# Score matmuls on 32 rows a tile, masks and indices turned on TensorE, new load order, merged score units, maxima split on GpSimd

## What was changed

The score matmuls of blocks S and C, and the matmul that adds the maxima in every softmax block, take all 32 rows of a row group. The query transpose writes each value twice (rows 16 to 31 repeat rows 0 to 15), the keys of block C are loaded twice into a wider KP in four transfers in place of one, and the exponential's scale is halved (0.25 to 0.125). The mask bias of block 0 also uses 32 rows, 31 of which hold zero. In blocks 0 and C a unit of S covers both query tiles in a full bank, so there are two units where there were four, and M reduces 128x960 elements at a time. X moves from VectorE to GpSimd with the same four operations. The mask and the index are loaded once for both slots in long rows and turned on TensorE by a new step marksT; the loads one byte or one index at a time are gone, as is step rows1. The weights of block 0 are loaded by SyncE in a new order, in between the samples' data, and no longer by ScalarE. ORDER and TURNS are new throughout; step shape comes after the first score units.

```diff
     "S": (4, "d"), "S3": (2, "d"), "OTT": (1, "d"), "OUT": (1, "d"), "qk": (1, "d"), "qc": (1, "d"), "k3": (1, "d"),
-    "f2": (1, "d"), "OUT3": (1, "d"),
+    "f2": (1, "d"), "marksT": (1, "d"), "OUT3": (1, "d"),
...
-    "cnorm.0.0 cscale.0.0 xnorm.0.0 cT.0.0 xscale.0.0 k.0.0 km.0.0 xT.0.0 masks.0.0 v.0.0 q.0.0 shape.0.0 "
-    "shift.C.0 S.0.0 M.0.0 S.0.1 S.0.2 M.0.1 load.C.0 M.0.2 S.0.3 X.0.0 NT.0.0 kv1.1.0 M.0.3 ST.0.0 rows1.0.0 "
...
+    "cnorm.0.0 cscale.0.0 xnorm.0.0 xscale.0.0 cT.0.0 xT.0.0 masks.0.0 k.0.0 km.0.0 q.0.0 marksT.0.0 v.0.0 S.0.0 "
+    "S.0.1 M.0.0 M.0.1 load.C.0 X.0.0 X.0.1 shape.0.0 shift.C.0 NT.0.0 ST.0.0 NT.0.1 kv1.1.0 PV.0.0 ST.0.1 "
+    "kvout.1.0 gather.1.0 OTT.0.0 PV.0.1 OTT.0.1 ONT.0.0 OUT.0.0 gather.1.1 outnorm.0.0 xnorm.1.0 xT.1.0 q1.1.0 "
...
+            def load(part, name):
+
+                at, width = offsets[name]
+                sp.dma_start(W[:, at:at + width], wall[:, at:at + width]).then_inc(weights_in[part], 16)
+
             for s in range(B):
                 sp.dma_start(CX[s][:, :], ctx[s]).then_inc(ctx_loaded[s], 16)
-            for s in range(B):
-                sp.dma_start(X[s][:, :, :], x[s].rearrange("(t p) c -> p t c", p=P)).then_inc(x_loaded[s], 16)
-            for s in range(B):
-                sp.dma_start(MROW[s][:, :], mask[s:s + 1, :].to_broadcast([P, C])).then_inc(marks_loaded[s], 16)
-                sp.dma_start(MCOL[s][:, :], mask[s:s + 1, :].rearrange("a n -> n a")).then_inc(marks_loaded[s], 16)
-            for s in range(B):
-                sp.dma_start(IDX[s][:, :], idx[s:s + 1, :].rearrange("a (t p) -> p (a t)", p=P),
-                             allow_slow_non_contiguous=True).then_inc(idx_loaded[s], 16)
+            sp.dma_start(X[0][:, :, :], x[0].rearrange("(t p) c -> p t c", p=P)).then_inc(x_loaded[0], 16)
+            load("k0", "k0")
+            sp.dma_start(X[1][:, :, :], x[1].rearrange("(t p) c -> p t c", p=P)).then_inc(x_loaded[1], 16)
+            load("q0", "q0")
+            sp.wait_ge(marks_cleared, 1)
+            sp.dma_start(MROW[0:P:32, :], mask.rearrange("(a s) n -> a (s n)", a=1).to_broadcast([4, B * C])).then_inc(marks_loaded, 16)
+            sp.dma_start(IDX[:, :], idx.rearrange("s (t p) -> (s t) p", p=P)).then_inc(idx_loaded, 16)
+            load("v0", "v0")
             sp.dma_start(ROWS8[:, :], rows).then_inc(rows8_in, 16)
-            for blk in ("1", "S"):
-                at, width = block_at[blk], dict(BLOCK_WIDTHS)[blk]
-                sp.dma_start(W[:, at:at + width], wall[:, at:at + width]).then_inc(weights_in[blk], 16)
+            for blk in ("1", "0", "S"):
+                if blk == "0":
+                    load("0", "o0")
+                else:
+                    at, width = block_at[blk], dict(BLOCK_WIDTHS)[blk]
+                    sp.dma_start(W[:, at:at + width], wall[:, at:at + width]).then_inc(weights_in[blk], 16)
...
                     sp.wait_ge(gathered[s], 1)
                     sp.wait_ge(ctx_out[s], 32)
-                    sp.dma_start(KP[s].rearrange("p (h d) -> p h d", d=HD), by_position(s, 3, C))\
-                      .then_inc(ckv_in[s], 16)
+                    for m in range(2):
+                        for r in range(2):
+                            sp.dma_start(KP[s].rearrange("p (m k r d) -> p m r k d", m=2, k=8, r=2)[:, m, r],
+                                         by_position(s, 3, C).rearrange("n (k m) d -> n m k d", m=2)[:, m]).then_inc(ckv_in[s], 16)
                     sp.dma_start(VA[s][0:C, :, 0:HD], by_position(s, 4, C)).then_inc(ckv_in[s], 16)
...
+                if st.name == "X":
+
+                    gp.wait_ge(d_empty[s], cleared("S", blk, 2 * i + 1 if blk == "S" else i, s))
+                    top = MX[s][:, i, :, :].rearrange("p q (j m) -> p q j m", j=4)
+                    rest = MXR[s][:, :, :].rearrange("p q (j m) -> p q j m", j=4)
+                    part = MXB[s][:, i, :, :].rearrange("p q (j r) -> p q j r", j=4)
+                    gp.tensor_copy(part[:, :, :, 0:2], top).then_inc(var_ready, 1)
+                    gp.wait_ge(var_ready, sums[0] + 1)
+                    gp.tensor_tensor(rest, top, part[:, :, :, 0:2], ALU.subtract).then_inc(var_ready, 1)
+                    gp.wait_ge(var_ready, sums[0] + 2)
+                    gp.tensor_copy(part[:, :, :, 2:4], rest).then_inc(var_ready, 1)
+                    gp.wait_ge(var_ready, sums[0] + 3)
+                    sums[0] += 3
+                    gp.tensor_tensor(part[:, :, :, 4:6], rest, part[:, :, :, 2:4], ALU.subtract).then_inc(max_split[s], 1)
...
-            for name, part in (("k0", "k0"), ("q0", "q0"), ("v0", "v0"), ("o0", "0")):
-                at, width = offsets[name]
-                act.dma_start(W[:, at:at + width], wall[:, at:at + width]).then_inc(weights_in[part], 16)
...
-                                           scale=0.25).then_inc(a_empty[s], 1)
+                                           scale=0.125).then_inc(a_empty[s], 1)
...
             dve.memset(ZEROS[:, :], 0.0).then_inc(zeros_ready, 1)
-            dve.memset(ONEB[:, :], 1.0).then_inc(selectors, 1)
+            dve.memset(MROW[:, :], 0).then_inc(marks_cleared, 1)
+            dve.memset(ONEB[:, :], 0.0).then_inc(selectors, 1)
             for s in range(2):
                 dve.memset(VA[s][:, :, :], 0.0).then_inc(values_padded[s], 1)
                 dve.memset(MXB[s][:, :, :, :], 0.0).then_inc(selectors, 1)
+            dve.wait_ge(selectors, 3)
+            for j in range(4):
+                dve.memset(ONEB[32 * j:32 * j + 1, :], 1.0).then_inc(selectors, 1)
...
                 if st.name == "masks":
 
-
-                    dve.wait_ge(marks_loaded[s], 32)
-                    dve.tensor_scalar(BIAS[s][:, :], MROW[s][:, :], -1.0, BIG, ALU.add, ALU.mult)
-                    dve.tensor_scalar(MBIAS[s][:, :], MCOL[s][:, :], -1.0, BIG, ALU.add, ALU.mult)
-                    dve.tensor_copy(MASK[s][:, :], MCOL[s][:, :]).then_inc(masks_ready[s], 1)
+                    dve.wait_ge(marks_loaded, 16)
+                    dve.tensor_scalar(BIAS[:, :, :].rearrange("p s n -> p (s n)"), MROW[:, :], -1.0, BIG, ALU.add, ALU.mult)
+                    dve.tensor_copy(MARKS[:, :], MROW[0:1, :]).then_inc(marks_ready, 1)
+                    dve.wait_ge(idx_loaded, 16)
+                    dve.tensor_scalar(NEAR[:, :], IDX[:, :], -2.0, float(C + 1), ALU.max, ALU.min).then_inc(marks_ready, 1)
+                if st.name == "marksT":
+
+                    b = bank(st)
+                    dve.tensor_scalar(MBIAS[:, :], b[0:C, 4:6], -1.0, BIG, ALU.add, ALU.mult)
+                    dve.tensor_copy(MASK[:, :], b[0:C, 4:6]).then_inc(masks_ready, 1)
+                    for t in range(B):
+                        ins = dve.tensor_scalar(ROW1[t][:, :], b[:, 2 * t:2 * t + 2], float(2 + FIRST_ROW[t]), None, ALU.add)
+                    ins.then_inc(d_empty[s], 1)
...
                 if st.name == "M":
 
-                    p, qt = i // 2, i % 2
-                    n = P * (1 + qt) if blk == "S" else C
                     x = AT["S", blk, i, s]
                     for e in range(2):
                         dve.wait_ge(d_full[s], x.full + 1 + e)
-                        src = PS[s][:, x.banks[2 * e]:x.banks[2 * e] + 2, 0:2 * n].rearrange("p a (m n) -> p a m n", m=2)
-                        dve.tensor_reduce(MX[s][:, p, qt, 4 * e:4 * e + 4].rearrange("p (a m) -> p a m", a=2), src, AX.X,
-                                          ALU.max, negate=True).then_inc(d_empty[s], 1)
-                if st.name == "X":
-
-                    dve.wait_ge(d_empty[s], cleared("S", blk, 2 * i + 1, s))
-                    top = MX[s][:, i, :, :].rearrange("p q (j m) -> p q j m", j=4)
-                    rest = MXR[s][:, :, :].rearrange("p q (j m) -> p q j m", j=4)
-                    part = MXB[s][:, i, :, :].rearrange("p q (j r) -> p q j r", j=4)
-                    own(dve.tensor_copy(part[:, :, :, 0:2], top))
-                    own(dve.tensor_tensor(rest, top, part[:, :, :, 0:2], ALU.subtract))
-                    own(dve.tensor_copy(part[:, :, :, 2:4], rest))
-                    dve.tensor_tensor(part[:, :, :, 4:6], rest, part[:, :, :, 2:4], ALU.subtract).then_inc(max_split[s], 1)
+                        b = PS[s][:, x.banks[2 * e]:x.banks[2 * e] + 2, :]
+                        if blk == "S":
+                            p, qt = i // 2, i % 2
+                            n = P * (1 + qt)
+                            dst = MX[s][:, p, qt, 4 * e:4 * e + 4].rearrange("p (a m) -> p a m", a=2)
+                            src = b[:, :, 0:2 * n].rearrange("p a (m n) -> p a m n", m=2)
+                        else:
+                            dst = MX[s][:, i, :, 4 * e:4 * e + 4].rearrange("p q (a m) -> p a q m", a=2)
+                            src = b[:, :, 0:4 * C].rearrange("p a (q m n) -> p a q m n", q=2, m=2)
+                        dve.tensor_reduce(dst, src, AX.X, ALU.max, negate=True).then_inc(d_empty[s], 1)
...
```

(162 more changed lines are left out.)

## The computation

```python
# x (2,256,256), ctx (2,120,256), idx (2,256), mask (2,120); 16 heads of width 16
x = rmsnorm(x + softmax(mask, (rms(x)@Wq)(rms(ctx)@Wk)^T / 4) (rms(ctx)@Wv) @ Wo)     # block "0"
w = relu(q k^T / 4)**2 where |context row - idx| <= 1                                # block "1"
x = x + (w / sum(w)) v @ Wo
x = ln(x + causal_attention(x @ w_qkv.T) @ w_sa_out.T)                               # block "S"
x = ln(x + softmax(q(x) k(ctx)^T / 4) v(ctx) @ w_ca_out.T)                           # block "C"
x = ln(x + relu(x @ w_ff1.T + b1) @ w_ff2.T + b2)                                    # block "F"
out = ln(x + softmax((x@W_Q)(ctx@W_K)^T / 8)(ctx@W_V) @ W_O)                         # block "3", heads of width 64
```

## Baseline

| quantity | value |
|---|---|
| time, median of 3 runs | 289.81 us (289.46 to 290.57) |
| profiled execution | 289.52 us |
| span of its slowest core (core 1) | 287.5 us |
| spans of the 8 cores | 277.4 to 287.5 us |
| mean granted TensorE clock of core 1 | 0.933 of full speed |
| PE busy | 246.0 us (86%) x2010 |
| DVE busy | 150.5 us (52%) x337 |
| ACT busy | 110.2 us (38%) x225 |
| POOL busy | 55.0 us (19%) x79 |
| chain that ended last | PE 68%; DVE 8%; DMA 8%; ACT 7%; issue 4% |

### Its profile

The page is one execution under the profiler, slowest core; times in us unless marked ns, Lnnn a source line. Parts: engine busy times, 40 slices in busy tenths (PEclk is TensorE's granted clock), DMA queues, the critical chain, the costliest instruction groups (busy, mean ns, idle before and its releaser), DMA issues.

```text
span 287.5 us, 5005 instructions; the slowest of 8 cores (277.4 to 287.5 us)
## 1 busy us (share of the span) xinstructions
PE 246.0 (86%) x2010; PEld 178.1 (62%) x2010; DVE 150.5 (52%) x337; ACT 110.2 (38%) x225; POOL 55.0 (19%) x79
## 2 busy tenths in 40 slices
PE   1478898888999889899967988977999999999993
PEld 0465445466785466556755464555888878877872
DVE  3011861338997978610378870147103369996136
ACT  4563028656212001457331127422450134788210
POOL 5110100235000000000027000003600115576302
PEclk9997699999999999779999965599999999999999
DMA  6347149493000013869000060000000000000002
GB/s 159 111 140 247 55 129 372 155 354 111 2 0 0 2 36 56 197 60 196 3 1 0 16 278 2 0 2 0 1 2 0 0 0 3 0 2 2 0 0 73
DMA packets 23348, 19.92 MB, mean 69 GB/s; under 512 B 17894, under 2 KB 20302, under 8 KB 22046
## 3 DMA queue, kind: packets, MB, share of 16 engines
q1 hardware_dynamic: 22030, 15.40, 18.9%
q0 software_dynamic: 576, 3.15, 3.1%
q10 hardware_dynamic: 720, 1.06, 1.4%
HBM read 16.52 MB, written 3.09 MB: 68 GB/s over the span
## 4 chain that ended last, share of the span: by engine, by line
PE 68%; DVE 8%; DMA 8%; ACT 7%; issue 4%; SPq 3%; POOL 1%; POOLq 0%; DVEq 0%
PE PS L982 36%; PE PS L1189 5%; DMA ROWS<-rows 5%; PE PS L1139 4%; PE PS L1237 3%; PE PS L1154 3%; DMA W<-wall 3%; PE PS L1212 3%; PE PS L1203 3%; ACT PT L717 2%; DVE XN L964 2%; PE PS L1246 2%; PE PS L1030 2%; PE PS L1177 2%; PE PS L1232 1%
## 5 line engine op out<-in xcount | busy, mean ns | idle before, releaser
L841 DVE TENSOR_REDUCE MX<-PS 128x4 f32<-128x480 f32 (+2 forms) x48 | 33.3, 747 | 16.0 <-PE PS L1116 9.3
L561 POOL TENSOR_TENSOR RSTD<-VAR,NHALF 128x2 f32<-128x2 f32 (+1 forms) x10 | 9.1, 909 | 156.7 <-DVE VAR L954 156.7
L982 PE MATMUL PS<-W,XT 128*128 128x256 f32 (+1 forms) x128 | 34.7, 415 | 3.9 <-ACT XT L664 1.6
L982 PE MATMUL PS<-XT,W 128*128 128x256 f32 x144 | 34.8, 397 | 1.2 <-issue 1.2
L982 PEld LDWEIGHTS PS<-XT,W 128*128 128x128 f32 x144 | 28.3, 200 | 5.6 <-issue 1.4
L982 PEld LDWEIGHTS PS<-W,XT 128*128 128x128 f32 x128 | 23.1, 190 | 11.3 <-issue 3.2
L982 PE MATMUL PS<-W,WIDE 128*128 128x256 f32 x128 | 28.7, 381 | 0.7 <-ACT WIDE L701 0.7
L982 PEld LDWEIGHTS PS<-W,WIDE 128*128 128x128 f32 x128 | 23.9, 190 | 4.6 <-ACT WIDE L701 1.2
L910 DVE TENSOR_SCALAR SUM<-PS 128x16 f32<-128x16 f32 x12 | 2.1, 172 | 46.2 <-PE PS L1246 46.2
L1189 PE MATMUL PS<-U 16*128 16x128 f32 (+3 forms) x256 | 21.2, 456 | 1.3 <-ACT MXT L705 1.1
L982 PE MATMUL PS<-W,CT 128*120 128x256 f32 (+1 forms) x48 | 20.4, 560 | 0.2 <-DMA W<-wall 0.2
(11 more groups left out here) (154 smaller groups left out, 406.2 us busy)
## 6 DMA issues: line engine op xcount, KB each, us to landing
W<-wall SPq DMA_DIRECT2D x9, 1024.0 KB, 8.1
scratch<-WIDE SPq DMA_DIRECT2D x6, 240.0 KB, 7.2
W<-wall ACTq DMA_DIRECT2D x4, 256.0 KB, 8.2
ROW<-rows SPq DMA_DIRECT2D x1, 1024.0 KB, 11.0
X<-x SPq DMA_DIRECT2D x2, 256.0 KB, 8.0
scratch<-WIDE SPq DMA_DIRECT2D x2, 256.0 KB, 2.6
VS<-scratch SPq DMA_DIRECT2D x4, 128.0 KB, 5.2
out<-XN SPq DMA_DIRECT2D x4, 128.0 KB, 1.7
```

Of the source, the lines that this page charges most:

```text
L561: gp.tensor_tensor(RSTD[s][:, part], VAR[s][:, part], NHALF[:, part], ALU.pow).then_inc(rstd_ready[s], 1)
L841: dve.tensor_reduce(MX[s][:, p, qt, 4 * e:4 * e + 4].rearrange("p (a m) -> p a m", a=2), src, AX.X, ALU.max, negate=True).then_inc(d_empty ...
L982: ins = pe.matmul(out, lhs[k], rhs[k], start=(k == 0), stop=(k == len(lhs) - 1))
```

## A guess before measuring

The prediction took the kernel as bound by TensorE for most of its span, in three stretches at half clock. It wrote 289.8 - 8 - 5 - 2 + 3 = 275.8 us and predicted 275.5 us, range 267 to 285 us.

## On the chip

Run time went down by 7.9%.

| | before | after |
|---|---|---|
| time, median of 4 runs | 289.63 us (287.94 to 290.57) | 266.82 us (264.48 to 268.29) |
| ratio | 1 | 0.9211 (95% interval 0.9131 to 0.929) |
| profiled span, slowest core | 287.5 us | 264.9 us |
| spans of the cores | 277.4 to 287.5 us | 260.8 to 264.9 us |
| PE busy | 246.0 us | 231.2 us |

The change takes 22.8 us off.

The account below looks back on a forecast made before the run.

Parts of the forecast that it names:

- Filled rows and the granted clock: Blocks S and C: half-clock stretches come from matmuls using 16, 6 or few rows of a group; filling them gives 8 us.
- the rival by which the clock doesn't follow rows: Also half the start's 7 us lost, half of twelve splits on the chain: 292.3 us; slower by over 0.5%: chance 0.05.
- The start gives 7 us: Start of block 0: 5 us from scores no longer waiting for the gain table, 2 us from the dense step at 0.50.
- The merged units count zero: Block C: merged units save VectorE overhead but overlap less, counted as zero.
- The split of the maxima on GpSimd costs 3 us: Four small GpSimd operations in series take 1 us with waits, twelve times, perhaps a third on the chain: 3 us lost.

## Review

### Why the time came out below the range

**Outcome.** The change took 22.8 us off (289.63 to 266.82 us, ratio 0.9211). The forecast was 275.5 us with 267 as the lower end of the range. The main single cause is the filled rows: alone they gave 8.0 us on the kernel before, and taken back alone they cost the changed kernel 12.9 us. TensorE's mean granted clock on the slowest core went from 0.933 to 0.973 with them alone, and from 0.982 to 0.926 with them alone taken back; the kernel before had 0.51 from 168 to 188 us, in the attention on the context. The other large parts are the new order of the steps, the move of the maxima's split from VectorE to GpSimd, and the new start. Built up on the kernel before, and counted by ratios to it:

| step | ratio | us of 289.6 |
|---|---|---|
| 32 rows | 0.9724 | -8.0 |
| and the new start | 0.9562 | -4.7 |
| and merged score units | 0.9654 | +2.7, within the intervals |
| and the new order of the steps | 0.9422 | -6.7 |
| and the split of the maxima on GpSimd (the whole change) | 0.9211 | -6.1 |

The forecast's sum doesn't follow from its own terms, 8 us off for the rows, 5 and 2 off for the start and 3 on for the moved split: 289.8 - 8 - 5 - 2 + 3 is 277.8 us and not 275.8. So the terms stood for 12 us, and 22.8 came.

The order was not run by itself; its row is the difference between two kernels that both have the split on VectorE, though at different places. Their intervals touch (0.951 to 0.9797 and 0.9329 to 0.9515), but on cores that were granted full clock all through the two middle attention blocks (S, causal, and C, on the context) these take 89.7 us in the old order, without merged units, and 82.9 us in the new one, with them. The rows are worth more at the slowest core once the rest is in: with them alone taken back, the changed kernel took 279.7 us, 12.9 us more.

**Filled rows and the granted clock: held, and the size as well on the kernel before.** It was argued that TensorE, fully busy at 0.50 in the score stages, does so in matmuls that fill only 16 or 6 rows of a group of 32. That the clock comes up when they are filled was the author's assumption, and the 8 us an estimate from some 25 us of low stretches. With the rows alone, the kernel before took 281.69 us, ratio 0.9724, which is 8.0 us; the blocks concerned took 90.6 in place of 97.8 us on average, and block S, at 0.50 from 121 to 125 us before, ran at 1.00 from 118 to 122 us on core 3. With the rows alone taken back from the changed kernel, TensorE was busy for 5.00 of 5.00 us at a granted 0.50 again (165 to 170 us), and the time was 279.7 us. So the rival by which the clock doesn't follow rows and the time is 292.3 us is out. How busy TensorE is doesn't tell the two apart: in block S it was busy for 4.00 of 4.00 us at 0.50 before and at 1.00 after. Rows aren't all of it either, as single stretches stayed low with 32 rows (0.66 in one with the rows alone, 0.79 in one of the changed kernel), and the 16-row scores of block S ran at 1.00 from 88.6 to 108.4 us (core 1) with the rows taken back. What decides between these isn't shown.

**The start gives 7 us: right for when block S begins, 2.3 us too high for the time.** The forecast was 5 us for no longer waiting for the gain table and 2 us for a dense step, four wide matmuls among the first scores, at half clock. Block S begins 7.4 us earlier on average. But loads, masks and indices alone gave 4.8 us of that, and 4.7 us of the time when put on top of the rows; the rest came with the new order and the moved split. The dense step took 3.71 us at 0.50 and takes 1.96 us at 1.00, which is nearly the 2 us counted. Filled rows alone don't bring this: with 32 rows in the mask bias and the old start, block 0 still had a low stretch on seven of the eight cores, as before. With the new start in the old order it had one (a slice at 0.8) on three cores with 1 row and on none with 32, so the start does most of it and the rows may have a share.

**The merged units count zero: held as far as the runs go.** In the old order they moved the ratio from 0.9562 to 0.9654, with overlapping intervals. What they are worth inside the new order wasn't run.

**The split of the maxima on GpSimd costs 3 us: this is the step that failed, and with the wrong sign.** A split is four small operations on the row maxima, twelve times in the program. The forecast counted 1 us for each on GpSimd, with a third of them on the chain, and took nothing off for what the same four operations had taken on VectorE. Moving the split back to VectorE raised the time from 266.82 to 272.99 us (ratio 0.9422 against 0.9211), so in the new order the move gave 6.1 us.

With its waits a split takes 1.05 us on GpSimd, as forecast, but it took 0.80 us on VectorE, so 0.25 us are added; a third of twelve would be 1 us. The operations alone are 836 ns and 703 ns, a ratio of 1.19. In exchange 12 x 703 ns = 8.4 us of work leave VectorE. In blocks S and C its busy time on the slowest core was 48.8 us with the split moved back and 42.8 us with it on GpSimd. With the split on VectorE, its maxima, splits and query transposes are the chain in block C for 8.3 us on end, and TensorE, which waits for them, is busy 5.55 us of that. On cores granted full clock all through, blocks S and C take 82.9 us with the split on VectorE and 80.4 us without, so 2.5 us are this queue and not the clock. On average over the cores the move gives 3.1 us in these blocks, 2.1 us ahead of them and 0.5 us behind. The clock may have a share in the first two: between the two cut points it was 0.94 on the slowest core with the split on VectorE and 0.96 after, and ahead of them 0.82 over 15 us on core 5, where after had 0.96 over the same 15 us; how large that share is isn't shown.

**A term that was left out: the new order of the steps.** The forecast used the order only for when the scores can begin, and gave it no term of its own, without a reason. The step from the old order to the new one measured -6.7 us.

**How the terms add up.** The forecast's terms come to -12 us and the measured ones to -22.8 us. Of the 10.8 us between them the split makes 9.1 (3 forecast, -6.1 measured) and the order 6.7; the start, counted 2.3 us too high, and the merged units, at +2.7 us within the intervals, take 5.0 back. That 275.5 us is 8.7 us off and not 11 is luck: it comes from the slip in the sum.

The kernel before has TensorE as its chain in block C for most of the time, granted 0.63 on average from 160 to 187 us: VectorE isn't in the chain there. Whether the moved split is worth as much in the old order wasn't run.

**What gave time back.** The last stage, from the end of block C's attention, grew from 93.0 to 95.9 us while TensorE's busy time in it was nearly the same on the slowest cores (84.95 and 85.67 us). It is 96.4 us with the rows taken back from the changed kernel, 96.4 us with the split back on VectorE, and 93.3 us in the old order with new rows, start and merged units, so it belongs to the new order. Which step in it is to blame wasn't tried.

### What to carry to other kernels

Read the granted clock beside the busy time. In block S of this kernel TensorE was busy for 4.00 of 4.00 us at 0.50 with scores and maxima on 16 and 6 rows (before, and after with the rows taken back), and for 4.00 of 4.00 us at 1.00 with 32 (after). Where a kernel looks like this one did, try how much of a row group its matmuls fill before looking for gaps. Repeated or zero rows up to the full group cost the matmul nothing here: at a granted 1.00 a score matmul of block S on 256 columns averaged 400 ns with 16 rows (the changed kernel with the rows taken back) and 400 ns with 32 (the changed kernel), and the mask bias of 480 columns 363 ns with 1 row and 361 ns with 32. Filling them gave 8.0 us.

A slower engine can be the right place for small work: price what it frees on the old engine in the stage where that engine is the chain, and not only the added latency; and count as added only what is more than the old engine took. And rows, loads and merged units in the old order show only part of what is there: 12.8 of the 22.8 us came with the new order and the moved split, or 10.1 if counted from the kernel without merged units.

### What the runs showed of the hardware that wasn't expected

- The granted clock differed with the filled rows at the same busy time: with TensorE busy all 4.00 us of a stretch in block S it was 0.50 before (121 to 125 us) and 1.00 after (117 to 121 us), and with the rows alone taken back from the changed kernel it was 0.50 again over 4.00 busy us (118 to 122 us). The transposed scores of block C average 391 ns after and 522 ns with the rows taken back. With 1 row in the mask bias the changed order had a low slice (0.7) in block 0 on one core of eight at most.
- GpSimd took 197 ns for a 128x16 cast and 221 ns for a 128x16 subtraction, against 176 ns for either on VectorE; four in series with their waits take 1.05 and 0.80 us.
- A low stretch took some cores and spared others (with the rows taken back, 0.50 to 0.57 from 110 to 125 us on core 1, 0.77 or above on core 4), and the spans spread: in the new order 265.5 to 278.0 us with the rows unfilled against 260.8 to 264.9 us with them filled, in the old order 277.4 to 287.5 us against 272.5 to 279.9 us.
- A granted clock of 0.82 was seen with TensorE nearly always busy: 0.82 over 15 us in which it was busy 14.31 us, on a core of the new order with the split on VectorE.
